# Moving a fifth token block's projection, norm and FFN into the last scan stage of a two-layer tower

## The diff under test

Block 3 of unit 1 is left out of unit 1's own output stage (the loops over blocks run over three) and becomes the first of five late blocks in unit 3's scan. The plan of the late work is made by `late_plan`: the blocks begin in slots 1, 26, 51, 77 and 102 of 128, the 16 steps of the output projection take 10 slots, the 8 of the FFN take 5, from the 20th slot of the block on. The order of the last unit's transfers follows the slots. Counts of semaphores follow.

```diff
-PO, PF = 16 + 3, 8 + 3
...
-OUT_AT = {2: (0,), 3: (1, 2), 4: (3,), 5: (4, 5), 6: (6,), 7: (7, 8), 9: (9, 10), 10: (11,), 11: (12, 13),
-          12: (14,), 13: (15,)}
-FFN_AT = {26: (16,), 27: (17, 18), 28: (19,), 29: (20, 21), 30: (22,), 31: (23,)}
-TURN_AT = 23
+MOVED = 1
+LATE_FROM = (1, 26, 51, 77, 102)
+O_STEPS = (1, 2, 1, 2, 2, 1, 2, 2, 1, 2)
+TAKE_AT, STATS_AT, STD_AT, NORM_AT, TURN_AT, TURNED_AT = 13, 14, 17, 17, 18, 21
+FFN_FROM, F_STEPS, DONE_AT = 20, (1, 2, 2, 2, 1), 27
+LATE_BLOCKS = [(LATE - 1, t) for t in range(4 - MOVED, 4)] + [(LATE, t) for t in range(4)]
+LATES = len(LATE_BLOCKS)
+
+
+def late_plan():
+
+    steps, at = {}, {}
+
+    def put(slot, name, b):
+        at.setdefault(slot, []).append((name, b))
+
+    for b, s0 in enumerate(LATE_FROM):
+        n = b * STEPS
+        for s, count in [(s0 + k, c) for k, c in enumerate(O_STEPS)] + \
+                        [(s0 + FFN_FROM + k, c) for k, c in enumerate(F_STEPS)]:
+            steps[s] = steps.get(s, ()) + tuple(range(n, n + count))
+            n += count
+        assert n == (b + 1) * STEPS
+        put(s0 + len(O_STEPS) - 1, "summed", b)
+        put(s0 + TAKE_AT, "take", b)
+        put(s0 + STATS_AT, "stats", b)
+        put(s0 + STD_AT, "std", b)
+        put(s0 + NORM_AT, "norm", b)
+        put(s0 + TURN_AT, "turn", b)
+        put(s0 + TURNED_AT, "turned", b)
+        put(s0 + FFN_FROM + len(F_STEPS) - 1, "ffn", b)
+        put(s0 + DONE_AT, "done", b)
+    return steps, at
+
+
+LATE_STEPS, LATE_EVENTS = late_plan()
+
+
+def blocks(K):
+
+    return range(4 - MOVED) if K == LATE - 1 else range(4)
...
-            return 4 * (min(K + 2, UNITS) + phase(K))
+            return 4 * min(K + 2, UNITS) + tiles_before(phase(K))
...
+        def tiles_before(I):
+
+            return 4 * I - (MOVED if I >= LATE else 0)
+
+        def po_before(I):
+
+            return I * (DT - 1) + tiles_before(I)
+
+        def pf_before(I):
+
+            return I * (KT - 1) + tiles_before(I)
+
+        def late_events(slot, *names):
+
+            return [(name, b) for name, b in LATE_EVENTS.get(slot, ()) if name in names]
...
+                    K, t = LATE_BLOCKS[tb]
+                    sp.dma_start(ytb, y_dram[K * DT:(K + 1) * DT, :, t * P:(t + 1) * P]
                                  .rearrange("j p t -> p j t")).then_inc(s_lty, 16)
...
+                    for at_ in range(8):
+                        slot = j * 8 + at_
+                        for _, b in late_events(slot, "done"):
+                            late_out(b)
+                            if b + 1 < LATES:
+                                late_h(b + 1)
+                        for n in LATE_STEPS.get(slot, ()):
+                            late_w(2 * n + HALVES)
+                            late_w(2 * n + HALVES + 1)
+                        for _, b in late_events(slot, "turn"):
+                            if b + 1 < LATES:
+                                late_y(b + 1)
+                        if at_ == 4 and j:
+                            sp.wait_ge(s_y, m)
+                            sp.dma_start(y_dram[m - 1, :, :], u[:, j - 1, :]).then_inc(s_ys[1 - j % 2], 16)
+                            if j < DT - 1:
+                                gate_load(LAST, j + 1, 1 - j % 2)
...
+                    slot = j * 8 + at_
+                    for n in LATE_STEPS.get(slot, ()):
+                        late_step(n)
+                    for name, b in late_events(slot, "summed", "turn", "ffn"):
+                        if name == "summed":
+                            pe.wait_ge(s_lth, 16 * (b + 1))
+                            late_residual(s_lto)
+                        elif name == "turn":
+                            pe.wait_ge(s_ltx, b + 1)
+                            for k in range(KT):
+                                ins = nc.tensor.transpose(sums[:, P * k:P * k + P], Xtb[:, P * k:P * k + P], ident[:])
+                            ins.then_inc(s_ltt, 1)
+                        else:
+                            late_residual(s_ltf)
...
-                def split_products(parts, w, first, last, done, order, free=None):
-
-                    for t in order if last else range(4):
+                def split_products(parts, w, first, last, done, order, free=None, K=K):
+
+                    for t in [t for t in (order if last else range(4)) if t in blocks(K)]:
...
+                order = [t for t in H_ORDER if t in blocks(K)]
+
+                def summed(pair, K=K, I=I, order=order):
+
+                    if pair in order:
+                        pe.wait_ge(s_h3, tiles_before(I) + order.index(pair) + 1)
...
+                    if n % 2 == 0:
+                        return
+                    for name, b in late_events(j * 8 + n // 2, "take", "std", "turned", "done"):
+                        if name == "take":
+                            act.wait_ge(s_lto, b + 1)
+                            nc.scalar.activation(Htb, sums, ACT.Copy).then_inc(s_lt3, 1)
+                        elif name == "std":
+                            act.wait_ge(s_var, norms_before(LAST) + b + 1)
+                            step.link(nc.scalar.activation(lnv[:, 0:1], mv[:, 0, 1:2], ACT.Ln, bias=eps5[:]))
+                            nc.scalar.activation(rstd[:, 0:1], lnv[:, 0:1], ACT.Exp, scale=-0.5).then_inc(s_rstd, 1)
+                        elif name == "turned":
+                            act.wait_ge(s_ltt, b + 1)
+                            nc.scalar.activation(xTtb.rearrange("p k t -> p (k t)"), sums, ACT.Copy).then_inc(s_ltT, 1)
+                        else:
+                            late_h4(b)
...
+                    for name, b in late_events(j * 8 + p, "stats", "norm"):
+                        if name == "stats":
+                            dve.wait_ge(s_lt3, b + 1)
+                            for h in range(2):
+                                ins = nc.vector.bn_stats(stats[:, 0, h, :], Htb[:, BANK * h:BANK * h + BANK])
+                            step.link(ins)
+                            nc.vector.bn_aggr(mv[:, 0, :], stats[:, 0, :, :]).then_inc(s_var, 1)
+                        else:
+                            dve.wait_ge(s_rstd, norms_before(LAST) + b + 1)
+                            ts_(Xtb, Htb, mv[:, 0, 0:1], rstd[:, 0:1], ALU.subtract, ALU.mult).then_inc(s_ltx, 1)
```

More of the change, by code:

```diff
@@ L984, in norms_late @@
         def norms_late(K):
[L986 to L991, removed]
+            return LATES if K == LAST else 0
+        def tiles_before(I):
[6 more added lines that the diff above has]
+            return [(name, b) for name, b in LATE_EVENTS.get(slot, ()) if name in names]
         def tiles(engine, body, first, last):
@@ L1088, in late_w @@
                 def late_w(q):
-                    if q >= UNITS * STEPS * 2:
+                    if q >= LATES * STEPS * 2:
                         return
@@ L1101, in late_y @@
                         sp.wait_ge(s_ltt, tb)
-                    sp.dma_start(ytb, y_dram[LATE * DT:(LATE + 1) * DT, :, tb * P:(tb + 1) * P]
+                    K, t = LATE_BLOCKS[tb]
+                    sp.dma_start(ytb, y_dram[K * DT:(K + 1) * DT, :, t * P:(t + 1) * P]
                                  .rearrange("j p t -> p j t")).then_inc(s_lty, 16)
@@ L1108, in late_h @@
                         sp.wait_ge(s_lts, tb * 16)
-                    sp.dma_start(Htb, rows(h_dram, LATE, tb)).then_inc(s_lth, 16)
+                    sp.dma_start(Htb, rows(h_dram, *LATE_BLOCKS[tb])).then_inc(s_lth, 16)
                 def late_out(tb):
                     sp.wait_ge(s_lt4, tb + 1)
-                    sp.dma_start(rows(out, LATE, tb), Htb).then_inc(s_lts, 16)
+                    sp.dma_start(rows(out, *LATE_BLOCKS[tb]), Htb).then_inc(s_lts, 16)
                 def last_transfers(j):
-                    m, tb, part = LAST * DT + j, j // 4, j % 4
-                    steps = late_steps(j)
+                    m = LAST * DT + j
                     if j < DT - 2:
@@ L1142, in _ @@
                         last_transfers(j)
-                    late_out(3)
+                    late_out(LATES - 1)
                 else:
@@ L1179, in _ @@
                         sp.dma_start(Hu[j - 4], rows(h_dram, K + 2, j - 4)).then_inc(s_hn[j % 2], 16)
-                    if j % 4 == 1:
+                    if j % 4 == 1 and j // 4 in blocks(K):
                         t = j // 4
@@ L1209, in _ @@
                         sp.wait_ge(s_wfs[n], 16 * (KT // 2))
-                for n, t in enumerate(OUT_ORDER):
-                    sp.wait_ge(s_h4, I * 4 + n + 1)
+                for n, t in enumerate([t for t in OUT_ORDER if t in blocks(K)]):
+                    sp.wait_ge(s_h4, tiles_before(I) + n + 1)
                     sp.dma_start(rows(out, K, t), H[:, t, :]).then_inc(s_out, 16)
-            sp.wait_ge(s_out, LAST * 64)
-            sp.wait_ge(s_lts, 64)
+            sp.wait_ge(s_out, 16 * tiles_before(LAST))
+            sp.wait_ge(s_lts, 16 * LATES)
```

(74 more changed lines are left out.)

## What the kernel has to compute

```python
def _L1_attn_ref(hidden_states, ...):
    ...
    xs = (jnp.swapaxes(delta, 0, 1), jnp.swapaxes(Bm, 0, 1), jnp.swapaxes(Cm, 0, 1), jnp.swapaxes(u, 0, 1))
    _, ys = jax.lax.scan(step, init, xs)
    y = jnp.swapaxes(ys, 0, 1) + u * D_param
    y = y * jax.nn.silu(gate)
    return y @ W_out.T
...
    h = h + _L1_attn_ref(_layernorm(h, axis=-1), ...)
    h = h + _L1_ffn_ref(_layernorm(h, axis=-1), L1_ffn_ternary, L1_ffn_scales)
    return h
```

## Baseline

| | us |
|---|---|
| time, median of 3 runs | 3387.99 (3387.76 to 3389.27) |
| the profiled execution's own time | 3383.23 |
| its span | 3381.4 |
| PE busy | 3001.3 (89%) |
| DVE busy | 2485.6 (74%) |
| ACT busy | 1624.2 (48%) |
| POOL busy | 1918.8 (57%) |

### One profiled run, no edit

How to read it: one execution, slowest core, us unless ns; L and a number is a source line. 1 busy time by engine, 2 the same in 40 slices (tenths; PEclk the granted TensorE clock), 3 DMA queues, 4 the chain that set the end, 5 groups by cost and what they waited for, 6 DMA issues and landing times.

```text
span 3381.4 us, 32670 instructions
## 1 busy us (share of the span) xinstructions
PE 3001.3 (89%) x9564; PEld 1764.1 (52%) x9564; DVE 2485.6 (74%) x2615; ACT 1624.2 (48%) x2939; POOL 1918.8 (57%) x978
## 2 busy tenths in 40 slices
PE   2699999899799999988999999889999888888788
PEld 1344444587455555864555557645555433333376
DVE  2546544344799997459999965599999499999835
ACT  1331422244577775235666642367777354544322
POOL 6133230000699995008999940199999289898700
PEclk9899999999899999998999999989999999899898
DMA  8423411397022223531222234212222334344252
GB/s 223 75 63 69 89 42 44 134 330 270 22 102 104 104 104 112 201 143 49 100 104 104 104 125 173 103 60 102 104 105 104 110 111 143 110 151 152 76 180 91
DMA packets 139946, 396.31 MB, mean 117 GB/s; under 512 B 15750, under 2 KB 31680, under 8 KB 127424
## 3 DMA queue, kind: packets, MB, share of 16 engines
q1 hardware_dynamic: 130624, 361.45, 30.4%
q0 software_dynamic: 9216, 33.56, 5.0%
HBM read 306.87 MB, written 88.08 MB: 117 GB/s over the span
## 4 chain that ended last, share of the span: by engine, by line
PE 23%; DVE 17%; POOL 9%; issue 8%; ACT 2%; DMA 1%; POOLq 0%; DVEq 0%; SPq 0%; ACTq 0%
DVE l_ps L1994 12%; PE l_ps L1486 12%; POOL l_dBu L1261 6%; DVE l_g L2008 4%; PE l_ps L1456 3%; PE l_ps L1410 3%; PE l_ps L1304 3%; PE l_ps L1367 1%; PE l_ps L1318 1%; POOL l_g L1245 1%; DMA l_w_out_rows<-in_w_out 1%; ACT l_ps L1740 1%; POOL l_s L1253 1%; POOL l_s L1279 0%; ACT L1747 0%
## 5 line engine op out<-in xcount | busy, mean ns | idle before, releaser
L1994 DVE TENSOR_TENSOR_SCAN l_ps<-l_ps,l_dBu 128x512 f32<-128x512 f32 x1024 | 1197.2, 1214 | 20.2 <-ACT l_ps L1740 12.3
L1261 POOL TENSOR_TENSOR l_dBu<-l_s,l_rep 128x2048 f32<-128x2048 f32 x256 | 1168.3, 4564 | 12.8 <-DVE l_ps L1994 12.3
L1456 PE MATMUL l_ps<-l_g,l_ident 128*128 128x512 f32 x1536 | 779.8, 633 | 179.3 <-DVE l_g L2008 178.4
L1740 ACT ACTIVATE l_ps<-l_s,l_cols 128x512 f32<-128x512 f32 x1024 | 684.7, 684 | 395.4 <-DVE l_g L2008 365.0
L2008 DVE TENSOR_TENSOR l_g<-l_ps,l_rep 128x1024 f32<-128x1024 f32 x512 | 626.6, 1224 | 36.6 <-DVE l_ps L1994 0.5
L1318 PE MATMUL l_ps<-l_Th,l_w_in_parts 128*128 128x512 f32 x1536 | 591.9, 442 | 0.1
L1456 PEld LDWEIGHTS l_ps<-l_g,l_ident 128*128 128x128 f32 x1536 | 296.5, 199 | 517.9 <-issue 282.9
L1253 POOL TENSOR_TENSOR l_s<-l_s,shared 128x512 f32<-128x512 f32 x64 | 81.6, 1275 | 647.2 <-DVE l_rep L1969 414.2
L1318 PEld LDWEIGHTS l_ps<-l_Th,l_w_in_parts 128*128 128x128 f32 x1536 | 288.6, 188 | 133.5 <-issue 78.7
L1245 POOL TENSOR_TENSOR l_g<-l_g 128x512 f32<-128x512 f32 x256 | 326.4, 1275 | 36.0 <-DVE l_g L2008 26.8
L1318 PE MATMUL l_ps<-l_Tl,l_w_in_parts 128*128 128x512 f32 x768 | 300.3, 391 | 0.0
(11 more groups left out here) (245 smaller groups left out, 4155.3 us busy)
## 6 DMA issues: line engine op xcount, KB each, us to landing
l_w_in_parts<-w_in_split SPq DMA_DIRECT2D x96, 1024.0 KB, 5.0
l_ring<-in_w_out SPq DMA_DIRECT2D x128, 256.0 KB, 3.1
l_w_out_rows<-in_w_out SPq DMA_DIRECT2D x48, 512.0 KB, 3.7
l_ring<-in_w_in SPq DMA_DIRECT2D x32, 512.0 KB, 5.4
w_in_split<-l_wh SPq DMA_DIRECT2D x32, 512.0 KB, 5.7
w_in_split<-l_wl SPq DMA_DIRECT2D x32, 512.0 KB, 6.8
gates<-l_sg_new SPq DMA_DIRECT2D x64, 256.0 KB, 2.0
l_sg_old<-gates SPq DMA_DIRECT2D x64, 256.0 KB, 2.7
```

What stands on the lines that cost most here:

```text
L1261: nc.gpsimd.tensor_tensor(dBu[:, q % 2, :, :], du[:, par, :].unsqueeze(1).to_broadcast([P, 4, BANK]), rep[:, 4 * q:4 * q + 4, :], ALU.mult)\
L1456: ins = nc.tensor.matmul(ps[:, YB, :], ident[:], g[:, p % 4, n, :], start=(at_ == 0 and n == 0), stop=False)
L1740: nc.scalar.activation(ps[:, HB + n % 4, :], delta[:, par, :], ACT.Exp, scale=column(j, A_0 + n))\
L1994: nc.vector.tensor_tensor_scan(ps[:, HB + n % 4, :], ps[:, HB + n % 4, :], dBu[:, (n // 4) % 2, n % 4, :], 0.0, ALU.mult, ALU.add)\
```

## Measured

The kernel needs nearly the same time, 0.2% more.

The changed kernel takes 3393.48 us (median of 20 runs, 3387.68 to 3398.4) against 3387.88 us for the kernel before (20 runs beside it): a ratio of 1.002, 95% interval 1.0013 to 1.0027. The profiled execution's span is 3389.2 us, against 3381.4. So the change makes the kernel slower by 5.6 us, as the balance of two terms of about 30 us each. The interval excludes no change at all, but it contains 1.002, so whether the slowdown is more or less than 0.2% is not settled.

What follows compares the result with a forecast made beforehand. TensorE was taken to bound unit 1's output stage and VectorE unit 3's scan, with TensorE lagging in crowded slots. 3388 - 28 + 36 gave 3396 us, stated as 3394 for absorbed lag, range 3374 to 3412.

Steps and rivals of the forecast that it cites:

- a gain of 28 us: Unit 1's output stage: 96 + 48 fewer products, at most 33 us, about 2 us of norm, less 5 to 8.
- a loss of 36: Unit 3's scan: five late blocks at 13.5 us each, 68 us, against 32 before, so 36 us more.
- shaded by 2: Whole kernel: the sum of 3396 us was lowered to 3394 because part of the lag may be absorbed.
- The chance of 0.45: Whole kernel: chance of slower, beside 0.28 for within 0.2% and 0.27 for faster.
- The norm: Unit 3's scan: each late block's norms add 5.5 us.
- The lag: Unit 3's scan: TensorE falling behind returns as waits of ScalarE and VectorE, 8 us per block in place of 2.5.
- a count of 15 slots: Unit 3's scan, FFN then next projection: 24 steps and two residuals, 67 us of TensorE against 54 of VectorE.
- The way to the other side: Unit 3's scan: four g buffers and light slots absorb most lag, 8 us per block, stage grows 10, 3370 us.

## Looking back

### Why the prediction was right

The prediction was 3394 us with slower as the likeliest side; 3393.48 was measured. It was a gain of 28 us against a loss of 36, shaded by 2. The two stages, the direction of each and the engine behind the loss were right. That the sum came out within 1 us is luck: terms inside the loss were off by more than that, against each other. The chance of 0.45 was for slower by more than 0.2% and 0.28 for less than that, and the measured ratio, 1.0013 to 1.0027, lies across that line.

**The main cause.** The fifth block and the denser packing bring unit 3's scan, where VectorE had set the pace, to a point where TensorE sets it for long stretches. With its late products halved in columns and all else kept, the kernel took 3346.2 us in place of 3393.48, and the scan 473.7 us in place of 520.2. VectorE's waits on TensorE, direct or by way of ScalarE's decays, fell from 48.1 us to 2.1. The traces, in us (dense packing: 16 projection steps in 10 slots in place of 12, 8 FFN steps in 5 in place of 6; joined: an FFN is followed at once by the next block's projection):

| version | unit 3's scan | VectorE's two waits | norms on VectorE |
|---|---|---|---|
| kernel before | 483.7 | 12.8 | 15.5 |
| four blocks, dense packing, 32 slots apart | 490.6 | 26.7 | 9.8 |
| four blocks, dense packing, joined | 505.1 | 36.3 | 15.6 |
| changed kernel (five blocks, dense, joined) | 520.2 | 48.1 | 19.0 |
| changed kernel, late products with half the columns | 473.7 | 2.1 | 17.6 |

In each row the scan without its waits and norms is 453 to 455 us, close to the 456 of VectorE's own pace. From the kernel before to the changed one the waits grew by 35.3 us and the norms by 3.5. The 36.5 us by which the scan became longer are more than the 28.9 that unit 1's stage gave back.

**The gain was right.** It was put at 28 of the 35 us that the missing quarter of the products and its norm are worth, less what loads and splitting would keep. With the block left out altogether the kernel took 3359.41 us in place of 3388.34, 28.9 less. In the trace the projection gave 15.4 of 21.9 us, the FFN 10.4 of 11.4, and the norm between them and the end of the stage about 1 us each. ScalarE's wait for W_out rows in this stage rose from 13.1 to 31.5 us, so the projection's missing 6.5 us fit the loads; no run took the loads apart from the splitting.

**The loss was right in sum, with terms mis-sized against each other.** The norm was put at 5.5 us a block and takes VectorE 3.8 in the changed kernel. The lag, what is left above VectorE's own 456 us without the norms, was put at 8 us a block in place of 2.5 and is 9.0 in place of 3.1. The four late blocks of the kernel before were put at 32 us and cost 27.7. These errors cancel: 5 x 13.5 - 32 = 35.5 expected, 64.2 - 27.7 = 36.5 measured. The shading by 2 us, for lag that is absorbed, was right in size by chance: the scan absorbed none of the 36, and 2.1 us came back behind it.

**Dense slots and joints both cost.** The prediction put the loss down to the FFN of one block being followed at once by the next projection, from a count of 15 slots, 67 us of TensorE against 54 of VectorE. In the trace the first such stretch took TensorE 70.3 us without a gap (69.99 busy), and VectorE lost 10.1 us in it (58.06 busy where 68.2 is its pace). Four blocks in the dense packing took 3388.75 us when they stood 32 slots apart, as much as the old packing (3388.34), and 3401.96 us joined. That looks as if only the joining cost time, but by the table VectorE's waits grew by 13.9 us with the dense packing alone, by 9.6 more with the joints and by 11.8 more with the fifth block. Between apart and joined 5.8 of the 14.5 us are norms that happened to stand in cheaper slots when apart. The first block of the changed kernel shows the same: its projection follows no FFN, and yet VectorE is busy for 9.68 us in place of 13.90 in the 14.3 us from 2718.51, 4.2 us lost.

How much lag fits without a loss is an estimate from these numbers. The joined stretch asks 16.6 us more of TensorE than VectorE's pace gives (70.3 less 53.7), and 10.1 were lost, so 6 or 7 us, somewhat under two slots of 3.58, passed into what the buffers allow.

**The way to the other side did not come.** It was that the g buffers and light slots take up most of the lag, for 3370 us and a stage only 10 us longer. The wait on the g buffers went from 0.5 to 15.8 us in all and that on ScalarE's decays from 12.3 to 32.3: both cushions were used up.

**The moved work is not the same work.** In unit 1's stage the block is 144 split products of 0.228 us (76.48 us for 336), 33 us. In unit 3's scan it is 48 plain float32 products of 0.857 us (3.43 us for four), 41 us, with residuals beside them. "FP8 and Floating Point Precision", section "TensorE Precision Notes", in the Trainium skill, says that true float32 takes four passes through the array. With one pass for each split product, an estimate by that rule makes a plain product as dear as four split ones, and three split ones a quarter cheaper than it. The traces come close: 0.857 against 0.228 is a ratio of 3.8, and three times 0.228 is a fifth less than 0.857.

### What to carry to other kernels

Work tucked into an engine's idle time has two budgets: the idle time of the whole stage, and the lag that the buffers allow within a stretch. Add up the host engine's time over each run of crowded slots and compare it with the pace of the engine that leads; what exceeds the spare lag comes back as waits, even where the stage as a whole would have room (here TensorE was busy for 403.3 of the 483.7 us before). To price such a move, time it once with the moved work left out, which gives the gain alone, and once with the moved work thinned but every wait kept, which gives the price of the host's time alone. And when two packings take the same time, compare the waits and the busy times in their traces before calling a term free: here 13.9 us of waits stood against 5.7 us of cheaper norms.

### What the runs showed of the hardware that was not expected

The granted clock did not add to the loss. In light slots between the stretches, where TensorE was busy for 9 to 10 of 14.3 us, it fell, to 0.74 over the 14.3 us before 2876 us and to 0.64 over those before 3091, while VectorE kept nearly its pace (14.12 and 13.29 us busy). In the joined stretch from 2775.81 to 2846.10 us it was 1.00, and over the whole scan it was 0.91 before and 0.92 after.

Repeating loads cost unit 3's scan nothing that could be seen either: the change moves 409.92 MB in place of 396.31, and the joined stretch runs at 223 GB/s, yet with the same loads and halved products VectorE's waits fell to 2.1 us. The one place where loads seem to bite is unit 1's projection, where a row of W_out now has 4.1 us in place of 5.5 to arrive and be split; the waits there rose, but no run kept the loads and took the splitting away.

The price of a norm depends on what GpSimd is doing. The norm's long instruction is the same everywhere, 128x1024 float32, and took 1.00 us at the shortest and 3.94 at the longest. In the kernel before (start us, us):

```profile
2797.54 4.51 POOL L1261 TENSOR_TENSOR l_dBu<-l_s,l_rep 128x2048 f32<-128x2048 f32 x1
2800.15 2.45 DVE L1985 TENSOR_SCALAR l_xT<-l_xT,l_mv,l_rstd 128x1024 f32<-128x1024 f32 x1
```

and with four blocks 32 slots apart in the dense packing:

```profile
2798.17 1.26 POOL L1328 TENSOR_TENSOR l_s<-l_spl,l_s 128x512 f32<-128x512 f32 x1
2798.98 1.00 DVE L2050 TENSOR_SCALAR l_xT<-l_xT,l_mv,l_rstd 128x1024 f32<-128x1024 f32 x1
```

In both pairs VectorE's instruction ends 0.55 us after GpSimd's (2802.60 against 2802.05, 2799.98 against 2799.43). It is so in all 26 norms of the six traces: each ended 0.54 to 0.56 us after the end of a GpSimd instruction that it overlapped. VectorE is listed as busy, but the instruction gets done only once GpSimd's is through, so it is long when it starts beside one of the 4.5 us instructions and short beside one of 1.26 us. Apart, with the blocks a multiple of eight slots from each other, all four started at the same place in the tile, beside a short one. No run moved the norm alone, so the 5.8 us between the two packings are read from the traces and not from a time.
